# A graph-attention kernel with its beginning rearranged and one subtraction moved from GpSimd to VectorE

**Trace summary.** How to read it: one execution, slowest core, us unless ns; L and a number is a source line. 1 busy time by engine, 2 the same in 40 slices (tenths; PEclk the granted TensorE clock), 3 DMA queues, 4 the chain that set the end, 5 groups by cost and what they waited for, 6 DMA issues and landing times.

```text
span 1063.1 us, 14669 instructions
## 1 busy us (share of the span) xinstructions
PE 1041.6 (98%) x5204; PEld 870.6 (82%) x5204; DVE 832.1 (78%) x1272; ACT 717.2 (67%) x1021; POOL 346.3 (33%) x164
## 2 busy tenths in 40 slices
PE   6899999999999999999999999999999999999998
PEld 5688888888888887888888888887888888888886
DVE  6777788788788877878787778779885666598886
ACT  4866666667667667667667757767884565577775
POOL 0754546445545546445545545101000000000000
PEclk8999999999999999999999999999999999999999
DMA  9588788888888888988987988888997775699991
GB/s 201 126 206 226 221 204 226 249 211 220 254 211 222 245 215 220 240 215 218 243 213 219 252 215 305 277 367 342 400 362 277 255 289 215 228 356 405 414 386 41
DMA packets 120728, 270.93 MB, mean 255 GB/s; under 512 B 8016, under 2 KB 94800, under 8 KB 113232
## 3 DMA queue, kind: packets, MB, share of 16 engines
q1 hardware_dynamic: 118992, 269.22, 82.3%
q10 hardware_dynamic: 1664, 0.79, 0.4%
HBM read 195.00 MB, written 74.97 MB: 254 GB/s over the span
## 4 chain that ended last, share of the span: by engine, by line
PE 92%; DVE 3%; ACT 3%; issue 1%; DMA 1%; ACTq 0%; DVEq 0%
PE bank L975 15%; PE bank L987 10%; PE bank L1002 5%; PE bank L1082 5%; PE bank L1080 5%; PE bank L1081 5%; PE bank L1004 5%; PE bank L1003 5%; PE bank L1019 5%; PE bank L1017 5%; PE bank L1018 5%; PE bank L1075 5%; PE bank L1077 5%; PE bank L1076 5%; DMA xb<-in_L_gnn_W_r_dram 1%
## 5 line engine op out<-in xcount | busy, mean ns | idle before, releaser
L382 POOL TENSOR_TENSOR asplit<-turned,asplit 128x1024 fp32r<-128x1024 f32 x128 | 306.8, 2397 | 304.2 <-ACT asplit L774 304.1
L783 ACT ACTIVATE probT<-bank 128x512 fp32r<-128x512 f32 x256 | 138.9, 594 | 183.6 <-PE bank L987 183.4
L536 DVE TENSOR_SCALAR_CACHE_REDUCE slots<-bank 128x1024 f32<-128x1024 f32 x128 | 156.3, 1222 | 96.7 <-PE bank L975 96.5
L975 PE MATMUL bank<-keys,qsplit 128*128 128x512 f32 x768 | 199.3, 396 | 6.0 <-DVE slots L536 4.1
L568 DVE TENSOR_TENSOR probT<-bank,probT 128x512 fp32r<-128x512 f32 x256 | 163.2, 678 | 30.4 <-ACT probT L783 29.6
L975 PEld LDWEIGHTS bank<-keys,qsplit 128*128 128x128 f32 x768 | 143.8, 189 | 37.5 <-issue 3.4
L562 DVE STREAM_TRANSPOSE turned<-adj_raw 128x1024 f32<-128x1024 f32 x128 | 159.0, 1242 | 1.5 <-DMA adjT<-turned 1.2
L774 ACT ACTIVATE asplit<-turned 128x1024 fp32r<-128x1024 f32 x128 | 135.4, 1058 | 31.8 <-PE bank L1019 25.8
L792 ACT ACTIVATE slots<-slots,small 128x1024 f32<-128x1024 f32 x128 | 147.5, 1153 | 1.4 <-DVE small L549 1.0
L987 PEld LDWEIGHTS bank<-ident,slots 128*128 128x128 f32 x1024 | 120.2, 141 | 17.1 <-ACT slots L792 0.2
L987 PE MATMUL bank<-ident,slots 128*128 128x128 f32 x1024 | 133.5, 273 | 0.0
(11 more groups left out here) (161 smaller groups left out, 1762.3 us busy)
## 6 DMA issues: line engine op xcount, KB each, us to landing
adj_raw<-in_adj_dram SPq DMA_DIRECT2D x128, 512.0 KB, 8.5
adjT<-turned SPq DMA_DIRECT2D x128, 512.0 KB, 5.7
slots<-adjT SPq DMA_DIRECT2D x32, 2048.0 KB, 9.2
adj_raw<-adjT SPq DMA_DIRECT2D x24, 2048.0 KB, 9.4
h_dram<-h_new SPq DMA_DIRECT2D x14, 256.0 KB, 9.0
xb<-in_x_dram SPq DMA_DIRECT2D x32, 64.0 KB, 7.0
x_dram<-xb SPq DMA_DIRECT2D x8, 256.0 KB, 7.6
keys<-h_dram SPq DMA_DIRECT2D x2, 1024.0 KB, 11.2
```

Of the source, the lines that this page charges most:

```text
L382: nc.gpsimd.tensor_tensor(a_lo[n % 2], turned[n % NT], a_hi[n % 2].bitcast(f32), ALU.subtract)\
L536: nc.vector.tensor_scalar(slot[slot_of[b][j][i]], scores_of(n)[:, :], -1.0, None, ALU.mult, ALU.min, accum_out=pmin[:, b // 2 % 2, j, i:i ...
L975: last = mm(sco_ps[:, 512 * f:512 * (f + 1)], a, k[:, col:col + 512], start=s, stop=e)
```

**Starting point.**

| what | value |
|---|---|
| time, median of 3 (lowest to highest) | 1064.71 us (1064.34 to 1065.69) |
| the profiled execution: its time / its span | 1064.9 us / 1063.1 us |
| its mean granted TensorE clock | 0.994 |
| busy: TensorE, VectorE, ScalarE, GpSimd | 98%, 78%, 67%, 33% |
| one move of a score unit by VectorE (L536), mean | 1222 ns |
| one transposition of an adj unit by VectorE (L562), mean | 1242 ns |
| one exponential of a score unit by ScalarE (L792), mean | 1153 ns |
| TensorE busy in 35 to 40 us, 40 to 45 us, 45 to 50 us | 3.06, 2.94, 5.00 us |
| granted clock in 10 to 15 us, 20 to 25 us, 40 to 45 us | 0.50, 0.77, 0.82 |

**Task.**

```python
h = jnp.maximum(_layernorm(x, axis=-1), 0.0)             # x: 4096 x 128, adj: 4096 x 4096, float32
# first layer
H_l = h @ W_l;  H_r = h @ W_r                            # 128 x 128 weights
beta = jax.nn.softmax(H_l @ H_r.T, axis=-1)
x = x + adj @ h + gamma * ((beta @ h) @ W_h @ W_g)
# second layer
h = jnp.maximum(_layernorm(x, axis=-1), 0.0)
scale = jnp.sum(d_list * filt * d_list, axis=0)
x = x + adj @ (scale[:, None] * (adj @ (h @ weight))) + bias
```

**Change tried.**

- SyncE's queue loads both parts of the first half of x, one after the other; ScalarE's queue loads only W_l and W_r.
- ScalarE copies the product's operands and the high part of the weight product out of PSUM (VectorE before).
- ScalarE no longer loads the Exp table by a dummy activation ahead of its normalizations; it is loaded at the first exponential.
- GpSimd normalizes x tiles 24 to 31 in two groups of four with broadcast operands (before: 28 to 31, tile by tile; ScalarE did 24 to 27).
- The second half's turns and keys stand at cycles 3, 4 and 6 on TensorE, 3, 5 and 6 on ScalarE, and 5 and 6 on VectorE.
- VectorE transposes adj units 0 and 1 in cycles 3 and 4 (before 6 and 7).
- Score unit 8 waits for one move less; adj unit 0, whose bank it shares, waits for the eight moves.
- The filler transposes are 4, 50 and 6 in place of 14, 6 and 12.
- The low part of h2 for the last block is written by VectorE instead of GpSimd.

```diff
--- before.py
+++ after.py
@@ -135,7 +135,7 @@
 
         x_in = [sem(f"x_in{i}") for i in range(3)]; wlr_in = sem("wlr_in"); w_in = sem("w_in"); late_in = sem("late_in")
         ident_set = sem("ident_set"); ident_ok = sem("ident_ok"); dve_step = sem("dve_step")
-        stats_ok = sem("stats_ok"); xvar_ok = sem("xvar_ok"); xstd_ok = sem("xstd_ok"); rstd_ok = sem("rstd_ok")
+        g_hi_ok = sem("g_hi_ok"); stats_ok = sem("stats_ok"); xvar_ok = sem("xvar_ok"); xstd_ok = sem("xstd_ok"); rstd_ok = sem("rstd_ok")
         norm_ok = sem("norm_ok"); relu_ok = sem("relu_ok"); norm_pool = sem("norm_pool"); relu_pool = sem("relu_pool"); h_act = sem("h_act"); stat_hi_ok = sem("stat_hi_ok")
         stat_lo_ok = sem("stat_lo_ok"); pe_setup = sem("pe_setup"); products_ok = sem("products_ok")
         srow_ok = sem("srow_ok"); hT_raw = sem("hT_raw"); key_hi_ok = sem("key_hi_ok"); keyT_done = sem("keyT_done")
@@ -198,6 +198,10 @@
         add_cycle = {max(n + 1, UNITS * (c + 1) + 4): c for n, c in first_done.items()}
 
 
+        def turns_of(n):
+
+            return [n - 3] if n in (3, 4) else [u for u in first_units(n + TURN_AHEAD) if u > 1]
+
         def second_units(n):
 
 
@@ -289,8 +293,10 @@
 
                     sp.wait_ge(p_turned, {2: ONE - GB, 3: ONE - GB // 2, 4: ONE}[buf_of[m]])
                 sp.dma_start(loaded[buf_of[m]], adjT[c, g, m % 2]).then_inc(loaded2[buf_of[m]], 16)
-            for q in range(NQ):
-                sp.dma_start(xs[SQ * q:SQ * (q + 1), 0:8, :], xq[0, q][:, 0:8]).then_inc(x_in[0], 16)
+            for g in range(2):
+                for q in range(NQ):
+                    sp.dma_start(xs[SQ * q:SQ * (q + 1), 8 * g:8 * g + 8, :], xq[0, q][:, 8 * g:8 * g + 8])\
+                      .then_inc(x_in[g], 16)
 
             def load_x1(i):
 
@@ -392,12 +398,9 @@
             def h2_low(c):
 
                 pool.wait_ge(h2_hi_ok, c + 1)
-                if c < BLOCKS - 1:
-                    wait(pool, h2_kept, 32 * c)
-                    hi, lo = h2_new[:, 0], h2_new[:, 1]
-                else:
-                    hi, lo = block_tiles(h2_hi, c), block_tiles(h2_lo, c)
-                nc.gpsimd.tensor_tensor(lo, hn[:, :, :], hi.bitcast(f32), ALU.subtract).then_inc(h2_lo_ok, 1)
+                wait(pool, h2_kept, 32 * c)
+                nc.gpsimd.tensor_tensor(h2_new[:, 1], hn[:, :, :], h2_new[:, 0].bitcast(f32), ALU.subtract)\
+                  .then_inc(h2_lo_ok, 1)
 
             def step(ins, value):
 
@@ -410,17 +413,20 @@
                 nc.gpsimd.tensor_tensor(stat_lo[:, ts, :], xs[:, ts, :], stat_hi[:, ts, :].bitcast(f32), ALU.subtract)\
                   .then_inc(stat_lo_ok, 1)
 
-            def x_norm(t0):
+            def x_norm(i, t0):
 
                 pool.wait_ge(rstd_ok, 2)
-                for t in range(t0, t0 + 4):
-                    nc.gpsimd.tensor_scalar(xs[:, t, :], xs[:, t, :], xmom[:, 2, t:t + 1], xmom[:, 1, t:t + 1],
-                                            ALU.subtract, ALU.mult).then_inc(norm_pool, 1)
-                pool.wait_ge(norm_pool, 4)
-                nc.gpsimd.tensor_scalar(xs[:, t0:t0 + 4, :], xs[:, t0:t0 + 4, :], 0.0, None, ALU.max)\
-                  .then_inc(relu_pool, 1)
-
-            x_norm(HT + 12)
+                h = xs[:, t0:t0 + 4, :]
+                mean, rstd = (xmom[:, m, t0:t0 + 4].rearrange("p (t a) -> p t a", a=1).to_broadcast([P, 4, D])
+                              for m in (2, 1))
+                nc.gpsimd.tensor_tensor(h, h, mean, ALU.subtract).then_inc(norm_pool, 1)
+                pool.wait_ge(norm_pool, 2 * i + 1)
+                nc.gpsimd.tensor_tensor(h, h, rstd, ALU.mult).then_inc(norm_pool, 1)
+                pool.wait_ge(norm_pool, 2 * i + 2)
+                nc.gpsimd.tensor_scalar(h, h, 0.0, None, ALU.max).then_inc(relu_pool, 1)
+
+            x_norm(0, HT + 8)
+            x_norm(1, HT + 12)
             stat_low(0)
             stat_low(1)
             for n in range(-1, ONE + 16):
@@ -438,7 +444,7 @@
                     nc.gpsimd.tensor_tensor(srow, srow, fl[:, 2, :], ALU.add).then_inc(srow_ok, 1)
                 if n >= 16 and n % 16 == 14:
                     keep_x1(n // 16 - 1)
-                if n >= 16 and n % 16 == 15:
+                if 16 <= n < ONE and n % 16 == 15:
                     h2_low(n // 16 - 1)
 
         @block.vector
@@ -501,14 +507,10 @@
             dve.wait_ge(x_in[1], 16 * NQ)
             x_stats(8, HT)
             x_moments(0, HT)
-            dve.wait_ge(pe_setup, 1)
-            nc.vector.tensor_copy(wT[:, 0:2, :], misc[0][:, 0:2 * D].rearrange("p (a d) -> p a d", a=2))\
-              .then_inc(products_ok, 1)
             x_rstd(0, 0, HT)
             x_norm(4)
             x_norm(12)
-            dve.wait_ge(pe_setup, 2)
-            link(nc.vector.tensor_copy(g_hi[:, :], misc[1][:, 0:D]))
+            dve.wait_ge(g_hi_ok, 1)
             nc.vector.tensor_tensor(g_lo[:, :], misc[1][:, 0:D], g_hi[:, :].bitcast(f32), ALU.subtract)\
               .then_inc(products_ok, 1)
             for g in range(4):
@@ -629,6 +631,12 @@
                     last = nc.vector.tensor_scalar(hn[:, j, :], xb_all[:, c % 2, j], mom[:, 2, j:j + 1],
                                                    mom[:, 1, j:j + 1], ALU.subtract, ALU.mult)
                 last.then_inc(hn_ok, 1)
+
+            def h2_low_last():
+                c = BLOCKS - 1
+                dve.wait_ge(h2_hi_ok, BLOCKS)
+                hi, lo = block_tiles(h2_hi, c), block_tiles(h2_lo, c)
+                nc.vector.tensor_tensor(lo, hn[:, :, :], hi.bitcast(f32), ALU.subtract).then_inc(h2_lo_ok, 1)
 
 
             def low2(y):
@@ -666,12 +674,16 @@
             for n in range(-TURN_AHEAD, CYCLES + 4):
                 if 0 <= n < ONE:
                     score_move(n)
-                turns = first_units(n + TURN_AHEAD)
+
+                if n == 5:
+                    key_low(4)
+                    key_low(5)
+                if n == 6:
+                    key_low(6)
+                    key_low(7)
+                turns = turns_of(n)
                 for u in turns[:1]:
                     turn(u)
-                if n in (3, 5):
-                    key_low(n + 1)
-                    key_low(n + 2)
 
                 if n == 13:
                     dve.wait_ge(pe_setup, 3)
@@ -701,6 +713,8 @@
                             norm_moments(c)
                         if at == 13:
                             norm_second(c)
+                        if at == 15 and c == BLOCKS - 1:
+                            h2_low_last()
                     if at == (7 if c >= 0 else 11) and c + 2 < BLOCKS:
                         query_low(c + 2)
                 if 0 <= n - TR_LAG < ONE:
@@ -717,8 +731,6 @@
         @block.scalar
         def _(act):
 
-            for q in range(NQ):
-                act.dma_start(xs[SQ * q:SQ * (q + 1), 8:HT, :], xq[0, q][:, 8:HT]).then_inc(x_in[1], 16)
             for t, w in ((wl_sb, w_l), (wr_sb, w_r)):
                 act.dma_start(t, w[:, :]).then_inc(wlr_in, 16)
             def x_std(t0, t1):
@@ -746,6 +758,12 @@
             act.wait_ge(ident_ok, 2)
 
             nc.scalar.activation(small[:, 138:139], eps_sb[:, 0:1], ACT.Sqrt, bias=eps_sb[:, 0:1])
+
+            act.wait_ge(pe_setup, 1)
+            nc.scalar.activation(wT[:, 0:2, :], misc[0][:, 0:2 * D].rearrange("p (a d) -> p a d", a=2), ACT.Copy)\
+              .then_inc(products_ok, 1)
+            act.wait_ge(pe_setup, 2)
+            nc.scalar.activation(g_hi[:, :], misc[1][:, 0:D], ACT.Copy).then_inc(g_hi_ok, 1)
             act.wait_ge(xvar_ok, 1)
             x_std(0, HT)
             act.wait_ge(rstd_ok, 1)
@@ -762,8 +780,6 @@
             stat_high(1)
             act.wait_ge(xvar_ok, 2)
             x_std(HT, TILES)
-
-            nc.scalar.activation(small[:, 139:140], eps_sb[:, 0:1], ACT.Exp)
             act.wait_ge(rstd_ok, 2)
             x_norm(HT, HT + 8)
 
@@ -872,17 +888,16 @@
                 highs = first_units(n + 1)
                 for u in highs[:1]:
                     high(u)
-                if n == 2:
-                    x_norm(HT + 8, HT + 12)
-                if n in (3, 5):
+                if n == 3:
+                    key_high(4)
+                    key_high(5)
+                if n in (5, 6):
                     key_high(n + 1)
-                    key_high(n + 2)
                 if n == 8:
                     act.wait_ge(h_act, 16)
                     stat_high(2)
                 if n == 9:
-                    act.wait_ge(h_act, 20)
-                    act.wait_ge(relu_pool, 1)
+                    act.wait_ge(relu_pool, 2)
                     stat_high(3)
                 c, at = n // 16 - 1, n % 16
                 if 0 <= n < ONE and at == (7 if c >= 0 else 11) and c + 2 < BLOCKS:
@@ -926,10 +941,10 @@
             pe.wait_ge(wlr_in, 32)
             tr(misc[0][:, 0:D], wl_sb, ident[:, :])
```

(28 more changed lines are left out.)

**Forecast.** TensorE, busy 1041.6 of 1063.1 us, was taken to set the time, so only the beginning could win. Gains of 1.5, 1.5 and 1.3 us summed to 4.3 us, giving 1060.4 us, 8 times in 10 between 1057.8 and 1063.2.

**After the run.** The edit hardly moved the run time (-0.39%).

| | before | after |
|---|---|---|
| time, median (lowest to highest), 5 runs each | 1064.71 us (1063.86 to 1065.69) | 1059.98 us (1059.38 to 1062.46) |
| ratio to before, 95% interval | | 0.9961 (0.9950 to 0.9972) |
| the profiled execution: its time / its span | 1064.9 / 1063.1 us | 1062.46 / 1060.7 us |
| its mean granted clock | 0.994 | 0.995 |
| granted clock of the four other executions after | | 0.997 to 0.998 |

The kernel is 4.7 us faster. The profiled execution of after is the longest of its five; the others took 1059.38 to 1060.47 us, so its trace shows a smaller gain (2.4 us of span) than the median.

The account below looks back on a forecast made before the run.

Parts of the forecast that it names:

- earlier start of the scores: Beginning up to the first scores: weights issued first and x in one ordered queue start the scores 1.5 us before 22.61 us.
- shorter stretch: First eight score units: later table load, four normalizations off ScalarE, less waiting at the ninth, one more VectorE transposition; net 1.5 us.
- the clock: First three score units and first adj matmul after the idle time: less idle time speeds both places, 1.3 us together.
- feared other side: Ahead of h's turns: 50 half-speed fillers hold them until about 18.5 us; with GpSimd's longer chain, 1067.0 us; slower: 0.06.
- last block's low part on VectorE: Last block: one short subtraction on VectorE that TensorE does not wait for, 0 us.

**Why the prediction was right.**

The prediction was 1060.4 us, from three gains at the beginning: 1.5 us by an earlier start of the scores, 1.5 us by a shorter stretch of the first eight score units, and 1.3 us by the clock. Measured: 1059.98 us against 1064.71, ratio 0.9961 (0.9950 to 0.9972). The total was right, and the beginning is where nearly all of it was won, as forecast. Two of the terms have another size or another place, and one that was set to zero is not zero. That the 4.3 us of the sum lie so close to the 4.7 us measured is in part luck: the first term was too large for what it gave to the time, and others were too small.

The main cause of the measured outcome is the new order of the first nine score units, not the earlier start. With the new order alone the kernel took 1060.84 us, with the new beginning alone 1063.80 us, beside a kernel before of 1064.24 us. The order works in two ways. VectorE's two transpositions of adj and the making of the second keys fill time in which it waited, so from the second move to score unit 8 (the first unit that reads the second half of the keys) it takes 12.7 us and not 14.8. And TensorE's idle time ahead of that unit, which was 2.99 us, shrinks to 2.04 us, so that the work behind it can run at 2.4 GHz. It does not always: of the five traces with 2.04 to 2.07 us of idle time there, two show a granted clock of 1.00 in the five microseconds that hold the turns behind it, and three, the changed kernel's among them, 0.69 to 0.73. That idle time costs clock was shown directly: with the transpositions put back late the kernel took 1062.76 us; the same kernel with filler transposes in TensorE's 4.2 us of idle time took 1060.42 us, and its matmuls behind that idle time ran at a granted clock of 1.00 instead of 0.66.

- The earlier start of the scores, put at 1.5 us, is 2.1 us between the two traces (22.61 to 20.54 us), and 1.2 us against the kernel with the new order alone, whose old beginning reached the scores at 21.70 us. The step that failed was to add it to the time in full: the new beginning alone moved the median by 0.4 us with an interval of 0.9986 to 1.0003, and on top of the new order it is 0.9 us (1060.84 to 1059.98 us), which the intervals do not separate. The one execution of the new beginning alone that was profiled, the shortest of eleven, kept 2.2 us. It had a 3.0 us idle time ahead of score unit 8 and half speed behind it. What happened in its other executions is not in a trace; their granted clock (down to 0.992) is the only sign.
- The shorter stretch, put at 1.5 us net, was mis-sized: from VectorE's second move (of score unit 1) to score unit 8 the traces show 2.1 us. From score unit 0 to score unit 8, as the prediction counted, it is 19.4 us before, 18.2 after, where the first units ran at half speed, and 17.3 with the new order alone. With the table load and the keys put back as before, the kernel took 1061.65 us and this part was 13.8 us; with the transpositions and the wait of unit 8 put back it was 14.5 us. The prediction charged VectorE's extra transposition ahead of score unit 8. VectorE had time for most of it (2.86 us busy in 30 to 35 us before, 4.97 after), but it is not free: with both transpositions early the last of the second keys is done 12.7 us after the second move, with both late 12.0 us; the one extra was not run by itself. Not all of the 2.1 us reaches the end, though. With TensorE kept busy, so that no half speed blurs it, the late transpositions had their first use of the probabilities at 19.7 us behind the second move, and the early ones at 19.3: behind an early score unit 8 TensorE waits 0.95 us for ScalarE's exponential. So most of what the early transpositions gain seems to be held clock.
- The clock, put at 1.3 us for two places, cannot be read as one number. The profiled execution after has a mean clock of 0.995 against 0.994, and is at half speed in 20 to 25 us (0.50) and in part of 40 to 45 us (0.71); its time is 1062.46 us. The four others have 0.997 to 0.998 and 1059.4 to 1060.5 us. Of the 2.5 us between it and the median 0.9 us is the longer issue of its last stores (1.73 us against 0.79), so about 1.5 us may be clock. Of the two places named, both matter: half speed at the first units put the second move 1.8 us later (26.04 against 24.20 us), and half speed behind the idle time ahead of score unit 8 cost 1.6 us at the first use of the probabilities (46.5 against 44.9 us, with the late transpositions). By its first adj matmul (0.77 us before, 0.48 after) the prediction named the second.
- The fillers were thought to bring the turns of h forward at full speed, and did (turns at 13.08 us, 15.84 before). Without the 50 of them the kernel took 1060.55 us, which is not separated from 1059.98. The feared other side, 50 fillers that hold the turns until 18.5 us, came true only when x was put back on two queues: turns at 18.58 us and 1067.74 us. It came through the weights' late landing (10.56 us) and hardly through half speed: the 50 took 6.43 us, not the 11 us foretold.
- The last block's low part on VectorE was put at 0 us. The second layer takes 343.1 us instead of 343.6 from the last use of the probabilities to the last turn of rows, and one wait of 0.6 us is gone from TensorE. The step that failed was to look only for a wait of TensorE on this subtraction: the wait was for VectorE's next low part of adj, which took 2.32 us beside GpSimd's 2.30 us subtraction and takes 1.22 us with VectorE's own of 0.69 us ahead of it. Where the subtraction stays on GpSimd (before, and with the new beginning alone) the wait is there; in the nine kernels with it on VectorE it is not. This is read from traces; it was not run by itself.

The Trainium skill, "TensorE: Matmul & The Clock Gate", "Part 1: The HAM clock gate (the "warmup" mystery)", says that the slow clock is the default and activity releases it, and that the same kernel meets the change at different points from run to run. The runs agree: the same kernel with the new order alone took 1059.7 us at a mean clock of 1.000 and 1064.9 us at 0.993.

What stays open: how much of the 4.7 us is clock and how much is order in an average execution, as only one execution of each kernel has a trace. The mean clock of an execution does not settle it: at 0.997 or 0.998 the kernel before took 1063.7 to 1064.2 us (12 of its 53 executions beside the runs) and the changed one 1059.4 to 1060.5 us, but the kernel with the late transpositions, too, took 1061.5 to 1062.4 us at that clock and with the 36 fillers 1060.4 to 1060.7 us, so where the half speed falls counts as well as how long it lasts. Open is also whether the gains of 0.4 and 0.8 us by further fillers are real.

**What to carry to other kernels.**

Look for idle time of TensorE of a few microseconds ahead of dense work: moving work of another engine out of it is worth the idle time and, behind it, the half speed that follows, and filler transposes in it show the second part by itself (here 36 of them in 4.2 us of idle time took the kernel from 1062.8 to 1060.4 us). Before adding fillers, see that the load ahead of them cannot come late, since they wait with it (here 50 fillers behind a load that came at 10.6 us made 1067.7 us of 1060.0). A gain found at the start is not a gain at the end until the next wait is looked at: 2.2 us at the first score unit of one trace were 0.4 us in the median of eleven executions. And a single trace has its own luck: the same beginning reached the scores at 22.6 and at 21.7 us.

**What the runs showed of the hardware.**

- The same program's executions differ by up to 5 us of 1060 with their granted clock (0.993 to 1.000 in the kernel with the new order alone), while the kernel before stayed within 1063.7 to 1065.3 us at clocks of 0.992 to 0.998 in the runs beside it.
- Idle times of 2.99, 3.02 and 4.22 us of TensorE ahead of score unit 8 were followed by half speed in the traces; those of 2.04 to 2.07 us in three traces (0.71 in 40 to 45 us in the changed kernel) and not in two (1.00 with the new order alone).
- With broadcast operands GpSimd took 1.04 us for a 128x512 subtraction and 1.04 us for the product, 2.1 us for four tiles, where four tile-by-tile operations had taken 3.15 us.
- A 128x1024 subtraction on VectorE took 2.32 us while GpSimd ran a 128x512 subtraction of 2.30 us (2.31 us in the kernel with the new beginning alone), and 1.22 us where GpSimd did not. Not every operation of VectorE is longer beside GpSimd: a transposition took its usual 1.24 us at 42.01 us, with a GpSimd subtraction running from 41.95 us.
- The load of the Exp table took 1.28 us, and the exponential started 0.02 us behind it. The Trainium skill, "ScalarE: Activation LUTs", section "What ACT_TABLE_LOAD costs", gives the same 1.28 us and a drain that brings a switch to 2.66 us in all; no such drain shows in this trace at either place, and the measurement decides.
